# Chain steps moved from the MLP batches into the last attention turn, with three moved transfers and four banks for the rotation, in a conditioned transformer block on one core

**Profiler page.** How to read it: one execution, slowest core, us unless ns; L and a number is a source line. 1 busy time by engine, 2 the same in 40 slices (tenths; PEclk the granted TensorE clock), 3 DMA queues, 4 the chain that set the end, 5 groups by cost and what they waited for, 6 DMA issues and landing times.

```text
span 334.8 us, 7755 instructions
## 1 busy us (share of the span) xinstructions
PE 286.0 (85%) x2717; PEld 178.2 (53%) x2717; DVE 233.0 (70%) x758; ACT 146.4 (44%) x270; POOL 122.0 (36%) x311
## 2 busy tenths in 40 slices
PE   3887988888996996988998988899979999998974
PEld 2433454444443544556565665566556666666762
DVE  4758678966764886699989899976646655665231
ACT  3112104888673674556756745455421333221211
POOL 8810820806207159227147240242146123300000
PEclk9999999999997898799999999999999999997895
DMA  4934230232722122122312200000000000000013
GB/s 130 279 100 126 62 87 18 61 95 63 211 57 58 51 73 58 53 67 56 96 34 77 70 3 4 3 3 2 0 4 0 2 0 3 0 0 2 0 38 105
DMA packets 20285, 18.00 MB, mean 54 GB/s; under 512 B 3541, under 2 KB 18087, under 8 KB 20122
## 3 DMA queue, kind: packets, MB, share of 16 engines
q1 hardware_dynamic: 19314, 16.31, 17.9%
q10 hardware_dynamic: 934, 1.21, 1.3%
HBM read 12.32 MB, written 4.81 MB: 51 GB/s over the span
## 4 chain that ended last, share of the span: by engine, by line
PE 45%; DVE 29%; issue 9%; POOL 6%; DMA 3%; ACT 2%; SPq 2%; DVEq 0%; ACTq 0%; POOLq 0%
DVE nm L970 10%; PE pst L655 5%; PE m L509 4%; PE m L684 4%; PE m L304 4%; PE pst L281 3%; PE m L287 2%; DVE gm L778 2%; DMA qs<-nmT 2%; DVE qst L813 2%; PE m L281 2%; PE pst L282 2%; DVE gp L777 2%; PE pst L496 2%; DVE ef L936 2%
## 5 line engine op out<-in xcount | busy, mean ns | idle before, releaser
L1193 ACT ACTIVATE pex<-pst 128x1024 f32<-128x1024 f32 x64 | 65.7, 1026 | 21.8 <-PE pst L496 19.5
L970 DVE TENSOR_REDUCE nm<-ps 128x2 f32<-128x512 f32 x86 | 59.0, 688 | 17.8 <-PE ps L475 15.2
L509 PE MATMUL m<-pex,ve 128*32 128x256 f32 x512 | 35.7, 398 | 7.2 <-DVE ef L936 3.1
L970 DVE TENSOR_REDUCE nm<-pst 128x2 f32<-128x512 f32 x42 | 28.9, 687 | 8.0 <-PE pst L475 6.7
L1517 POOL TENSOR_TENSOR xin<-xin,res 128x288 f32<-128x288 f32 x16 | 12.7, 794 | 57.5 <-DVE res L989 57.5
L807 DVE TENSOR_SCALAR pm<-m 64x1 f32<-64x1 f32 x64 | 13.6, 212 | 28.0 <-PE m L304 27.1
L496 PE MATMUL pst<-qs,ks 56*128 56x256 bf16 x256 | 25.9, 280 | 4.5 <-DMA qs<-nmT 3.2
L287 PE MATMUL m<-gm,ident 64*64 64x65 f32 x126 | 24.1, 279 | 5.0 <-DVE gm L778 5.0
L475 PE MATMUL ps<-ks,qs 54*128 54x256 bf16 x172 | 26.9, 292 | 0.9 <-DVE nm L970 0.9
L287 PEld LDWEIGHTS m<-gm,ident 64*64 64x64 f32 x126 | 14.1, 157 | 24.8 <-issue 14.0
L1283 ACT COPY x2Ta<-pst 128x256 f32<-128x256 f32 x8 | 3.0, 372 | 52.3 <-PE pst L523 52.3
(11 more groups left out here) (255 smaller groups left out, 623.5 us busy)
## 6 DMA issues: line engine op xcount, KB each, us to landing
scr_qk<-parts SPq DMA_DIRECT2D x24, 144.0 KB, 2.0
qs<-scr_qk SPq DMA_DIRECT2D x96, 36.0 KB
ks<-scr_qk SPq DMA_DIRECT2D x72, 36.0 KB
gates<-scr_ada SPq DMA_DIRECT2D x2, 576.0 KB, 6.5
out_dram<-xin SPq DMA_DIRECT2D x8, 144.0 KB, 2.0
wr<-in_L_cond_W_dram SPq DMA_DIRECT2D x1, 1134.0 KB
xin<-in_x_dram SPq DMA_DIRECT2D x1, 864.0 KB, 5.3
ks<-scr_qk ACTq DMA_DIRECT2D x24, 36.0 KB
```

Of the source, the lines that this page charges most:

```text
L509: last = mm(m[32 * j:32 * j + 32, 0:L], ve[:, t % 3, mt, 4 * g + j, :], pex[:, n % 4, 2 * e + i, :], start=(mt == 0), stop=(mt == LT - 1))
L970: nc.vector.tensor_reduce(nm[:, lt, e, 2 * g:2 * g + 2], max_bank[(2 * (NS * b + n) + e) % 3].rearrange("p (h l) -> p h l", h=2), AX.X, AL ...
L1193: nc.scalar.activation(pex[:, n % 4, :, :], pst[0][:, :, :], ACT.Exp, scale=ATT_SCALE).then_inc(s("exp_done"), 1)
```

**Old kernel.**

| what | us |
|---|---|
| median of 3 runs | 336.33 |
| lowest and highest of them | 333.89, 341.47 |
| the profiled execution's own time | 336.5 |
| its span, first to last instruction | 334.8 |

**Task.**

```python
ada = silu(c) @ W_ada + b_ada
shift_msa, scale_msa, gate_msa, shift_mlp, scale_mlp, gate_mlp = split(ada, 6)
h = layernorm(x) * (1 + scale_msa) + shift_msa
x = x + gate_msa * attention(h, W_qkv, b_qkv, W_proj, b_proj)   # softmax over 256 keys
h = layernorm(x) * (1 + scale_mlp) + shift_mlp
x = x + gate_mlp * (gelu(h @ W_fc1 + b_fc1) @ W_fc2 + b_fc2)
U, _ = qr(P)                                    # 144 x 64
v = silu(cond) @ W.T + b                        # 2016 entries of a skew matrix A, 64 x 64, per batch
R = expm(A)
z = x @ U
out = x + (z @ R - z) @ U.T
```

**Modification.** Five edits, none of which alters the arithmetic:

1. In the last turn a second chain step stands at the end of each even slot (`late_steps`), so that the turn has twelve steps; the later steps are renumbered.
2. An MLP batch has six steps (`TAIL_STEPS`), the seventh one, inside the second down projection, is gone; batch 6 now has four steps where it had two.
3. On SP, the shift rows of the next batch's first half stand ahead of the write and the reading back of the skew entries (turn 1).
4. The parts and the stacking of the MLP weight go from turn 2 to turn 5 on POOL and SP, and the masking on POOL goes behind the second half's shift parts of turn 3.
5. The rotation uses the banks 4 and 5 and, in turn with them, 9 (which is `ps[1]`) and 7; and `x2_channels(7)` stands behind the second pair, `coordinates(7)` behind the third.

```diff
-    TAIL_STEPS = 7
+    TAIL_STEPS = 6
...
+        shared[9] = ps[1][:, :]
...
         def chain_steps(t, n):
-            at = PROLOGUE_STEPS + (t + 1) * NS + n
+            at = PROLOGUE_STEPS + (t + 1) * NS + n + ((n + 1) // 2 if t == B - 1 else 0)
             return range(at, at + 1)
+        def late_steps(t, n):
+            return range(0) if t < B - 1 or n % 2 else range(chain_steps(t, n).stop, chain_steps(t, n).stop + 1)
         def mlp_steps(t, i):
-            at = PROLOGUE_STEPS + (B + 1) * NS + (FIRST_STEPS + TAIL_STEPS * t if t >= 0 else 0) + i
+            at = PROLOGUE_STEPS + (B + 1) * NS + NS // 2 + (FIRST_STEPS + TAIL_STEPS * t if t >= 0 else 0) + i
...
-                down_projection(t, 1, range(0, 3))
-                chain(mlp_steps(t, 6))
-                down_projection(t, 1, range(3, FC + 1))
-            for p in range(BP):
-                if p == BP - 1:
-                    x2_channels(B - 1)
-                    coordinates(B - 1)
-                rotation(p, (4, 5))
+                down_projection(t, 1)
+            rotation(0, (4, 5))
+            rotation(1, (9, 7))
+            x2_channels(B - 1)
+            rotation(2, (4, 5))
+            coordinates(B - 1)
+            rotation(3, (9, 7))
...
@@ SP, turn t @@
+                if real(t + 1):
+                    shift(t + 1, 0)
                 if t == 1:
...
                     upper_rows(sp, range(0, 16, 2))
-                if real(t + 1):
-                    shift(t + 1, 0)
...
-                if t == 2:
+                if t == 5:
                     stack_weights(wfc1_r, 3 * C, FF, "wfc1_stacked", 8)
...
@@ POOL, turn t, behind shift(t, 1); EXPM is 3 @@
+                if t == EXPM:
+                    pool.wait_ge(s("up_loaded"), 16 * (R // 2))
+                    nc.gpsimd.affine_select(...).then_inc(s("up_masked"), 1)
...
-                if t == 2:
+                if t == 5:
                     weight_parts(1, wfc1_b, "mlp_loaded", 128, slice(3 * C, 3 * C + FF))
```

More of the change, by code:

```diff
@@ L202, in cond_seq_program @@
         place = {}
-        count = {4: 0, 5: 0, 6: 0, 7: 0, 8: 0}
+        count = {4: 0, 5: 0, 6: 0, 7: 0, 8: 0, 9: 0}
         def claim(pe, bank, name, b):
@@ L600, in turn_a @@
                         entries(n // 2 - 1, 7)
+                    chain(late_steps(t, n))
             pe.wait_ge(s("ident_ready"), 2)
@@ L1580, in _ @@
                     shift(t, 1)
+                if t == EXPM:
+                    pool.wait_ge(s("up_loaded"), 16 * (R // 2))
+                    nc.gpsimd.affine_select(out=up[:, :, :], in_=up[:, :, :], compare_op=ALU.is_gt, fill=0.0, base=0,
+                                            pattern=[[0, B], [1, R]], channel_multiplier=-1).then_inc(s("up_masked"), 1)
                 if t == 0:
@@ L1596, in _ @@
                     split(t + 3)
[L1597 to L1600, removed]
             added("proj", B - 2, res[:, :, :], "x1_ready")
```

**Estimate beforehand.** PE's order, with the chain's latency inside it, was taken to bound the MLP, with PE waits and clock falls elsewhere. 336.5 - 4.2 - 4.5 + 4.5 - 6.3 - 2.3 - 3.5 = 320.2 us; range 314 to 328.

**Effect.** Run time went down by 4.1%.

The changed kernel takes 323.04 us (median of 4 runs, 320.62 to 326.4), the kernel before 337.35 on the same chip (4 runs): a ratio of 0.9585, 95% interval 0.9457 to 0.9713. Run once more beside seven runs of the kernel before it had 322.06 against 337.28, 0.9514 (0.9434 to 0.9594). The forecast was 320.2. A ratio compares the means of the runs of either kernel that lie within 1.5% of its fastest one, while a median counts all runs.

The account below looks back on a forecast made before the run.

Parts of the forecast that it names:

- Shift rows: Start of turn 2: shift rows issued ahead of the entries let PE start its transposes earlier, gaining 4.2 us (low end 2.6).
- Weight parts and masking: Start of turn 3: moving both off POOL's path shortens PE's wait from 2.93 to about 0.9; 4.5 us gained (2.05 to 4.7).
- turn 5's 0.68: PE's wait in us for shift parts in turn 5, after which no fall of the clock follows.
- Twelve steps: Last turn: PE waits behind each added chain step, a loss of 4.5 us (2.0 to 7).
- 1.36 less 0.3 or 0.4: Last turn: PE's expected wait in us at an added step, with only scores between it and the next slot's step.
- The third rival: Last turn: short idle times drop the clock to 1.2 GHz, 13.5 us longer, 333.7 (0.04); through MLP's start 346.7 (0.03).
- Six steps a batch: MLP batches 0 to 5: without the middle close step 1.05 us gained each, 6.3 in all (low end 4.8).
- Batch 6: First step to down projection in batch 6: fewer close steps before it, so full clock; 2.3 us gained, or 0.7 lost.
- the forecast's three terms: Last turn and MLP: +4.5 for twelve steps, -6.3 for six steps a batch, -2.3 for batch 6.
- Banks and early transposes: End of kernel: last result's transposes start at 323.55 instead of 326.25; 3.5 us gained (2.0 to 4).
- The sum: Whole kernel: 336.5 - 4.2 - 4.5 + 4.5 - 6.3 - 2.3 - 3.5 = 320.2 us.
- The reading of the clock line: Whole profile: full PE clock nearly everywhere, seven or eight tenths in four places: slices 13/14, 16/17, 37/38 and the last.

**Why the prediction was right, and where not.**

*Shift rows:* The forecast was 4.2, and 4.15 was measured alone. POOL's parts were next, with a wait under 1 us, and the clock held: this term is right in its mechanism too.

*Weight parts and masking:* 4.5 against 4.66 alone. The reason given for the clock, that the wait comes near turn 5's 0.68, was right, but the masking was counted for 0.6 us of wait; in the profile where it stayed, the clock fell, and the masking cost 3.1. With only the weight parts moved, the gain in that profile was 1.6.

*Twelve steps:* +4.5 against +3.9 at full clock. The term was mis-sized: PE's waits are 0.7 us, since the forecast's 1.36 less 0.3 or 0.4 forgot that the matmul of the step itself is part of the 1.36. But in five of seven profiles of this order the clock falls for some 3 us in the turn, which then takes 23.8: +5.5. The falls begin 0.1 to 0.3 us behind the end of a wait for `qst`, the first of the four once and the last four times, and none of the four profiles with eight steps has a fall in the turn. The third rival's mechanism is there, at 1.6 instead of 13.5 us. The section "A second HAM failure mode: psum-queue depth-cycling" of "TensorE: Matmul & The Clock Gate" in the Trainium skill, which spoke against the steps, so agrees with these traces in kind: the granted clock goes to 0.50 and back among short waits.

*Six steps a batch:* -6.3 against -7.2 (1.72 in the MLP's start and batch 0, 5.44 in the other five, 1.09 each) in the profile with no fall there. Batch 0 gave more because a wait of 0.66 us for `qst` at its end is gone with the step. The chain has ceased to be the bound: PE is busy for 44.8 of 45.7 us.

*Batch 6:* -2.3 against -2.4, but the reason failed. "The close steps that precede the fall are fewer now, so I expect the full clock": with the close steps in place the batch went at full clock too, 3.88 us with the weight parts' edit alone and 3.89 with all but the steps. In the four kernels with eight steps in the last turn the MLP had one fall each, twice at batch 5's end and twice at batch 0's, for 1.5 to 2.9 us. With twelve it lies mostly in the last turn and costs 1.6. The two added steps themselves cost 0.5 (4.38 against 3.89). So the term was the price of a fall that the kernel before happened to have there, and that the number came out is luck. Without it the steps' own worth is 2.65 us by the estimate above, where the forecast's three terms make 4.1.

*Banks and early transposes:* -3.5 against -4.2. Against the same old end the banks alone give 3.2 and the early transposes alone 3.0, so the two overlap: the second adds 1.0 to 1.2 to the first. What the gain is depends on the old end, which is longer the more of it is at half clock (11.21 to 12.71); against the four of them it is 2.7 to 4.2.

*The sum:* 16.9 to 17.1 us were measured of 16.3 forecast, from the end of turn 1. The time fell by 14.3 and 15.2 all the same. The step that failed is the one that set the base: "it is 0.2 above the median of the three runs, so I do not correct for it". That execution's total was ordinary, but its first 100 us were the earliest of fourteen profiles, by 1 to 7 us, so the rest, of which the gain was counted, had been slower than usual. Two stretches bear that out: its end was the longest of the four old ones (by 0.5 to 1.5), and its fall in the MLP cost 2.9 us where the other three with eight steps lost 1.5 to 2.0. How the ordinary run of before divides is open all the same: it has one profile.

*The reading of the clock line:* "PE has its full clock nearly everywhere" is wrong for the first 56 us, where the line shows 9 and the matmuls ran at half clock; and the last slice shows 5, not seven or eight tenths. No term of the sum rests on either.

*Not tried:* a chain step elsewhere than in the last turn, and what makes PE's first full clock come early or late.

**What to carry to other kernels.**

A wait of the matmul engine is not priced by its length alone: 0.66 us on another engine cost 3.1 here, because the clock fell behind the longer wait. When a chain of small steps bounds a stretch, taking a step out of it pays (1.1 us a batch here), but look where it goes: of the 7.2 us that left the batches, 3.9 came back in the last turn, where only scores stand between a step and the next, and 0.6 behind batch 5. Reordering the steps under the same chain only moved the waits. Before adding terms up, see whether the parts of the profiled execution that are not touched are ordinary in it, not only its total; that takes a second profile.

**What the runs showed of the hardware that was not expected.**

- PE's wait of 1.55 us in turn 3 was followed by 6.7 us at 1.2 GHz. Waits of 2.58 to 2.97 us at the starts of turns 2 and 3 were followed by half clock six times of six, waits of 0.85 to 0.92 us there none of 21 times. Batch 0's wait of 1.6 us, which stands in twelve profiles, was followed by it in four.
- The clock's falls in the second half of the program move between executions of the same kernel: batch 0's end in one profile, the last turn in the other. With one and the same last turn, three executions of seven had a mean granted clock of 1.00 and the profiled one 10 us at half clock.
- The scores at the start of turn 0 ran at full clock (0.39 us) from 57.26 us on in one execution and at half clock (0.61) until 66.63 in another, with the same code up to there; the end of turn 1 moved by up to 7 us. A clock line that shows 9 is no evidence of full clock before that point: compare the durations of like matmuls (0.40 and 0.27 us in the kernel before).
